# An audio tower: float32 values, gate rows by DMA, and a gate applied to pairs of expert outputs

## The chip, the core and the metric

The kernel runs on one core of a Trainium2 chip. The metric is the device time of one execution in microseconds (us). Engines are named as in the profile: PE is TensorE's matrix multiplication and PEld its weight load, DVE is VectorE, ACT is ScalarE, POOL is GpSimd, and SP is SyncE, which here only starts DMAs.

## What is computed

There are B = 4 sequences of 750 rows and 64 channels. The reference, cut to what matters:

```
# window attention over 9 neighbours
score = einsum(tanh(qry[:, :, None, :] + key + b), v)
h = einsum(x_win, softmax(score))                    # 742 rows are left
# self-attention on LN(LN(h))
q, k, v = split(n @ qkv_w + qkv_b)
attn = softmax(q @ k.T + rel_bias) * scale
h = h + LN2((attn @ v) @ proj_w + proj_b)
# 8 experts, the best two of each row, on n = LN(h)
probs = softmax(n @ gate_w + gate_b)
cw = the two largest probs in their places, else 0
h = h + sum_e cw[:, e] * (gelu(n @ W1[e] + b1[e]) @ W2[e] + b2[e])
```

## The kernel before, in words

The order on every engine is written by hand: each engine has its own program, and the programs meet at semaphores. A sequence has 742 rows, cut into NT = 6 tiles of P = 126, so that a sequence is NP = 756 columns, and a half of it HALF = 378. The execution falls into four stages:

- **0 to 58 us** window attention;
- **58 to 84.1 us** LayerNorms, and q, k and v of all four sequences. In the first part of it POOL prepares split weights and clears a large tile (`cwS`, line 358), while DVE writes normalised rows (line 613);
- **84.1 to 166.8 us** 24 attention tiles, n = 0 to 23. PE transposes the probabilities of tile n (`probs_up`, line 1168), multiplies q and k of tile n+2 (`scores`, through line 977) and sums the values (`values`, line 1182). ACT takes the exponentials (line 922) and copies the transposed probabilities out of PSUM, rounded (`pT_h`, line 930); DVE adds the position bias and takes the maximum (line 645) and subtracts the rounded probabilities from the exact ones (`pT_l`, line 654). PE then takes 12 products a tile, 6 with `pT_h` and 6 with `pT_l`, against values that are kept as two parts side by side (`v_hl`);
- **166.8 to 264.3 us** the experts: 64 steps k, eight halves of a sequence by eight experts. `up(k)` (line 1235) takes two products with the halves `w1_h` and `w1_l` of W1 and a third (line 1243) in which `picker` spreads the row of gates of this expert over 128 partitions. ACT takes the gelu (line 964), DVE multiplies it by the spread gates (line 795), and `down` (line 1252) sums the products with W2 in PSUM over all eight experts, even ones in the upper 64 partitions of the result, odd ones in the lower. PE does this in turns: four `up`, then four `down` of six steps before (LAG = 6, TURN = 4). At the end of a half ACT copies the sum (`y_up`, line 806), PE transposes it (`y_rows`, line 1260) and DVE adds the two parts (`y_down`, lines 783 and 785).

Between attention and experts, each sequence has its second LayerNorm, residual, third LayerNorm and router. These run as numbered parts ("posts") between the tiles and the steps; the tables PE_POST, ACT_POST, DVE_POST and POOL_POST say at which slot each part stands: slots 0 to 23 are attention tiles, and x(k) is expert step k. The router of sequence 0 must be through before expert step 0, that of sequence b before step 16 b. In the router `pick` takes a maximum, compares, ranks and takes a maximum again, twice. Then PE transposes the gates, ACT and DVE store them as a rounded and a remaining part in `cwS`, and PE takes 12 products of them with b2, which go to `h1` as the start of the sum.

PSUM has eight banks. In the experts' stage before, `up` has two (k % 2), the spread gates two, the sums of `down` two (one for a half), the transposed result one and the posts one.

Of the kernel before, what the change touches and what calls it, by code (L numbers as in the profile page):

```python
# [12 lines left out]
WIN = 9  # L13
# [23 lines left out]
TALL = 72  # L37
CWS = (NT - 1) * E + TALL

# [17 lines left out]
def audio_tower(nc, xrow, xcol, w_qry, w_key, tok_v, tok_b, ln1_g, ln1_b, qkv_w, qkv_b, rtable, scale,  # L57
# [5 lines left out]
    with ExitStack() as ctx:  # L63
# [7 lines left out]
        table_ext = nc.dram_tensor("table_ext", (EXT,), F32)  # L71

        def f32(t):
# [20 lines left out]
        wproj = sb("wproj", [C, C])  # L94
        wvp = sb("wvp", [128, C])
# [11 lines left out]
        b2s = sb("b2s", [P, C])  # L107
        b2_h, b2_l = sb("b2_h", [P, C], F32R), sb("b2_l", [P, C], F32R)
        picker = sb("picker", [P, E, H], F32R)
# [7 lines left out]
        qkc_r = sb("qk_cw", [128, 3 * B * NP], F32R)  # L117
# [17 lines left out]
        v_hl = sb("v_hl", [P, B, NT, 2, C], F32R)  # L135
        nmax = sb("nmax", [P, 2])
        pr = xT[0:P, :, :]
        rsum, rinv = sb("rsum", [P, NT]), sb("rinv", [P, NT])
        pT_h, pT_l = sb("pT_h", [P, 2, NP], F32R), sb("pT_l", [P, 2, NP], F32R)

        ob, ol = (qbuf[0:P, n, 0:2 * NT * C].rearrange("p (b i c) -> p b i c", b=2, i=NT) for n in range(2))
        st2, st3 = sb("st2", [P, NT, 6]), sb("st3", [P, NT, 6])
# [10 lines left out]
        cwS = qkc_r[0:P, 2 * B * NP:3 * B * NP]  # L153
        qH = qkc_r[:, 0:B * NP].rearrange("p (b n) -> p b n", b=B)
        qL = [qkc_r[:, (B + b) * NP:(B + b + 1) * NP] for b in range(B)]
        RG, RW = 4, 8
        ge = kbuf.ap().rearrange("p j n -> p (j n)")[:, 0:RG * HALF].rearrange("p (k n) -> p k n", k=RG)
        gw = ts_f[:, 0:RW * HALF].rearrange("p (k n) -> p k n", k=RW)
        ysb = ts_f[:, RW * HALF:(RW + 2) * HALF].rearrange("p (k n) -> p k n", k=2)
        sc_at = (RW + 2) * HALF  # L160
        sc = ts_f[0:P, sc_at:sc_at + 2 * NW].rearrange("p (k n) -> p k n", k=2)
        pick_f = ts_f[0:P, sc_at:sc_at + E * H].rearrange("p (e h) -> p e h", e=E)
# [6 lines left out]
        pad_set, blank_set, ident_set, const_set, edge_set, mask_step, b2_blank = (  # L169
            sem("pad_set"), sem("blank_set"), sem("ident_set"), sem("const_set"), sem("edge_set"),  # L170
            sem("mask_step"), sem("b2_blank"))
# [6 lines left out]
        n3T_mm, lg_mm, lg_read, cwT_mm, b2_mm = sem("n3T_mm"), sem("lg_mm"), sem("lg_read"), sem("cwT_mm"), sem("b2_mm")  # L178
        tokv_in, tanh_w = sem("tokv_in"), sem("tanh_w")
        n1_even, n1_odd = sem("n1_even"), sem("n1_odd")  # L180
# [3 lines left out]
        hT_mm, hS_h, hS_l, k_mm, kS_h, kS_l, v_mm, v_h, v_l = (  # L184
            sem("hT_mm"), sem("hS_h"), sem("hS_l"), sem("k_mm"), sem("kS_h"), sem("kS_l"), sem("v_mm"),
            sem("v_h"), sem("v_l"))
        q_mm, q_h, q_l, s_mm, s_max, p_done = (sem("q_mm"), sem("q_h"), sem("q_l"), sem("s_mm"),
                                               sem("s_max"), sem("p_done"))
        pT_mm, pT_hi, pT_lo, pv_mm = sem("pT_mm"), sem("pT_hi"), sem("pT_lo"), sem("pv_mm")
        rinv_done, o_read, o_bias, var2, h1_done, var3, n3_done = (  # L190
            sem("rinv_done"), sem("o_read"), sem("o_bias"), sem("var2"), sem("h1_done"), sem("var3"),
            sem("n3_done"))
        pool_chain, post_dve, nS_h, nS_l, lg_shift, lg_exp, cw_done, cw_h, cw_l, base_done = (
            sem("pool_chain"), sem("post_dve"), sem("nS_h"), sem("nS_l"), sem("lg_shift"),
            sem("lg_exp"), sem("cw_done"), sem("cw_h"), sem("cw_l"), sem("base_done"))
        up_mm, cb_mm, gelu_done, gw_done, down_mm = (
            sem("up_mm"), sem("cb_mm"), sem("gelu_done"), sem("gw_done"), sem("down_mm"))
        y_copied, yT_mm, y_add, y_sum = sem("y_copied"), sem("yT_mm"), sem("y_add"), sem("y_sum")
# [11 lines left out]
        def x(*slots):  # L210

            return tuple(S0 + n for n in slots)

        PE_POST = by_slot((13.5, 14.5, 15.5, 20.5, 21.5, 23), (19, 20, 21) + x(5, 7, 9), x(11, 13, 15, 27, 29, 36),
                          x(26, 31, 33, 44, 46, 49))

        ACT_POST = by_slot((14, 15, 17, 21, 22), (19, 20, 22) + x(6, 8), x(12, 14, 18, 28, 30),
# [23 lines left out]
        def _(sp):  # L243
# [44 lines left out]
            for r0 in (0, LO):  # L288
                sp.dma_start(b2s[r0:r0 + E, :], b2).then_inc(ffnw_in, 16)
# [1023 lines left out]
```

## Time and profile before

| | us |
|---|---|
| runs of the kernel | 270.48 (median), 267.83, 270.99 |
| the profiled execution | 266.07 |
| its span in the profile | 264.3 |
| PE busy | 224.8 (85%) |
| DVE busy | 187.3 (71%) |
| ACT busy | 133.6 (51%) |
| POOL busy | 66.1 (25%) |
| mean granted clock of TensorE | 0.933 of full speed |

The profile is of one execution, and all stages and rows are times in its span, from 0 to 264.3 us. A matmul's row is a group of neighbouring equal ones: its start, the time from the start of the first to the end of the last, and how many records there are. Matmuls are pipelined, so that the time of a piece of PE's work is read from the start of one row to the start of the next. A plain float32 matmul leaves two records.

### The profile page before, as it was taken

Reading aid. Unit: us, or ns where it says so; the run is one execution under the profiler, and the core shown is the slowest. Engines: PE = TensorE matmul, PEld = TensorE weight load, DVE = VectorE, ACT = ScalarE, POOL = GpSimd, SP = SyncE. Lnnn points to the kernel's source line nnn. Section 1 sums busy time; section 2 is a strip of 40 time slices with the busy share of each in tenths; the row PEclk is TensorE's granted clock in tenths of the full one; section 3 lists DMA queues with packets and bytes.
Section 4 is the critical chain, followed back from the end, with each engine's and each line's share of the span. In section 5 each row is a group of like instructions: output and inputs, shape, how many; then the busy total and the mean of one; then the engine's idle time right before and its main releaser. Section 6 shows DMA issues by size and latency. Waiting matters only on the chain. (4 is left out here: it accounts for less than half of the span.)

```text
span 264.3 us, 4202 instructions
## 1 busy us (share of the span) xinstructions
PE 224.8 (85%) x1424; PEld 176.2 (67%) x1424; DVE 187.3 (71%) x524; ACT 133.6 (51%) x250; POOL 66.1 (25%) x90
## 2 busy tenths in 40 slices
PE   6766889962888899999898698969997998899993
PEld 5332269952888899998798597736563766557651
DVE  3669636489567678989989977875659774585552
ACT  1365732546344666575545436423574565563641
POOL 8000000539500001445725460530704000000000
PEclk9998999999579999999999979768997999799998
DMA  4150530000000000000000000000000100010011
GB/s 131 13 121 11 147 81 4 0 0 1 2 0 0 0 2 1 4 0 2 0 1 2 1 0 4 0 0 0 2 0 1 29 0 2 1 29 2 0 30 29
DMA packets 11911, 4.34 MB, mean 16 GB/s; under 512 B 10356, under 2 KB 11508, under 8 KB 11890
## 3 DMA queue, kind: packets, MB, share of 16 engines
q1 hardware_dynamic: 11410, 4.05, 6.6%
q8 instruction: 11, 0.18, 0.3%
q10 hardware_dynamic: 480, 0.03, 0.1%
q14 instruction: 10, 0.08, 0.1%
HBM read 3.32 MB, written 0.77 MB: 15 GB/s over the span
## 5 line engine op out<-in xcount | busy, mean ns | idle before, releaser
L964 ACT ACTIVATE kbuf<-ps,b1s 128x378 f32<-128x378 f32 x64 | 35.8, 574 | 42.6 <-PE ps L977 42.3
L795 DVE TENSOR_TENSOR ts<-kbuf,ps 128x378 f32<-128x378 f32 x64 | 34.4, 546 | 26.4 <-ACT kbuf L964 25.5
L930 ACT ACTIVATE pT_h<-ps 126x378 fp32r<-126x378 f32 x48 | 20.7, 484 | 26.6 <-PE ps L1168 26.6
L1243 PE MATMUL ps<-qk_cw,picker 126*128 126x378 f32 x64 | 25.2, 394 | 4.2 <-DVE ts L795 4.2
L977 PE MATMUL ps<-hS,w_h 128*128 128x378 f32 x64 | 26.7, 416 | 2.4 <-ACT kbuf L964 2.4
L654 DVE TENSOR_TENSOR pT_l<-ps,pT_h 126x378 fp32r<-126x378 f32 x48 | 24.2, 544 | 5.9 <-ACT pT_h L930 5.6
L1252 PE MATMUL ps<-ts,w2s 128*64 128x378 f32 x128 | 27.6, 555 | 0.0
L1182 PE MATMUL ps<-v_hl,pT_l 126*126 126x128 f32 x144 | 21.8, 282 | 5.0 <-DVE pT_l L654 4.8
L922 ACT ACTIVATE xT<-ts,nmax 126x742 f32<-126x742 f32 x24 | 22.0, 917 | 3.2 <-DVE nmax L645 3.2
L977 PE MATMUL ps<-kS,qk_cw 128*126 128x372 f32 x96 | 22.7, 361 | 0.8 <-DVE v_hl L591 0.8
L1182 PEld LDWEIGHTS ps<-v_hl,pT_l 126*126 126x126 f32 x144 | 18.7, 190 | 6.8 <-DVE pT_l L654 6.4
L645 DVE CUSTOM_DVE_ANT_0 ts<-ps,hankel 126x742 f32<-126x742 f32 x24 | 22.0, 920 | 1.3 <-PE ps L977 1.3
L977 PE MATMUL ps<-hS,w_l 128*128 128x378 f32 x64 | 22.5, 352 | 0.0
L977 PEld LDWEIGHTS ps<-hS,w_h 128*128 128x128 f32 x64 | 12.9, 202 | 14.3 <-issue 10.2
L1168 PE MATMUL ps<-ident,xT 126*126 126x126 f32 x144 | 20.1, 276 | 0.8 <-ACT xT L922 0.8
L1182 PE MATMUL ps<-v_hl,pT_h 126*126 126x128 f32 x144 | 19.9, 275 | 0.3 <-ACT pT_h L930 0.3
L1182 PEld LDWEIGHTS ps<-v_hl,pT_h 126*126 126x126 f32 x144 | 19.5, 195 | 0.9 <-ACT pT_h L930 0.8
L1020 PE MATMUL ps<-ts,v 128*64 128x378 f32 x72 | 14.2, 542 | 6.2 <-ACT ts L838 6.2
L1243 PEld LDWEIGHTS ps<-qk_cw,picker 126*128 126x128 f32 x64 | 13.0, 203 | 9.6 <-DVE ts L795 9.2
L977 PEld LDWEIGHTS ps<-kS,qk_cw 128*126 128x126 f32 x96 | 15.9, 194 | 1.0 <-issue 1.0
L302 DVE TENSOR_TENSOR ts<-qbuf,kbuf 128x765 f32<-128x765 f32 x18 | 16.0, 948 | 0.6 <-ACT kbuf L826 0.6
L838 ACT ACTIVATE ts<-ts 128x2295 f32<-128x2295 f32 (+1 forms) x8 | 13.1, 1636 | 6.2 <-DVE ts L302 6.2
(183 smaller groups left out, 450.4 us busy)
## 6 DMA issues: line engine op xcount, KB each, us to landing
xT<-in_x_columns SPq DMA_DIRECT2D x2, 375.0 KB, 3.5
hankel<-table_ext SPq DMA_DIRECT2D x1, 675.3 KB
xr<-in_x SPq DMA_DIRECT2D x4, 157.5 KB
out<-h SPq DMA_DIRECT2D x4, 157.5 KB
w1s<-in_L_ffn_W SPq DMA_DIRECT2D x2, 256.0 KB
w2s<-in_L_ffn_W SPq DMA_DIRECT2D x1, 256.0 KB
xr<-in_x SPq DMA_DIRECT2D x4, 30.0 KB
out<-h SPq DMA_DIRECT2D x4, 28.0 KB
```

Of the source, the lines that this page charges most:

```text
L302: return eng.tensor_tensor(ts[:, k % TS, r, :].rearrange("p (g i) -> p g i", i=WIN), q, key.to_broadcast([128, GROUPS, WIN]), ALU.add)
L645: nc.vector.tensor_tensor_reduce(out=sc[:, i % 2, :].rearrange("p (h m) -> p h m", h=2), in0=s, in1=bias, scale=-1.0, scalar=BIG, op0=ALU. ...
L654: nc.vector.tensor_tensor(pT_l[:, i % 2, c], ps[0:P, 4 + h, 0:HALF], f32(pT_h[:, i % 2, c]), ALU.subtract).then_inc(pT_lo, 1)
L795: nc.vector.tensor_tensor(gw[:, k % RW, :], ge[:, k % RG, :], ps[:, 2 + k % 2, 0:HALF], ALU.mult).then_inc(gw_done, 1)
L922: nc.scalar.activation(pr[:, i % 2, 0:NW], sc[:, i % 2, :], ACT.Exp, bias=nmax[:, i % 2:i % 2 + 1], scale=-1.0, accum_out=rsum[:, i:i + 1] ...
L930: nc.scalar.activation(pT_h[:, i % 2, HALF * h:HALF * h + HALF], ps[0:P, 4 + h, 0:HALF], ACT.Copy).then_inc(pT_hi, 1)
L964: nc.scalar.activation(ge[:, k % RG, :], ps[:, k % 2, 0:HALF], ACT.Gelu, bias=b1s[:, k % E:k % E + 1]).then_inc(gelu_done, 1)
L977: ins = mm(o, a, b, start=start and n == 0, stop=stop and n == len(pairs) - 1)
L1168: ins = tp(ps[0:P, 4 + m // 3, P * (m % 3):P * (m % 3) + P], pr[:, i % 2, P * m:P * m + P], ident[0:P, 0:P])
L1182: ins = mm(o, pT[:, i % 2, P * m:P * m + P], v_hl[:, b, m, :, :].rearrange("p l c -> p (l c)"), start=(part == 0 and m == 0), stop=(part = ...
L1243: mm(ps[:, 2 + k % 2, 0:HALF], picker[:, e, :], cwS[:, HALF * n:HALF * n + HALF], start=True, stop=True).then_inc(cb_mm, 1)
L1252: mm(ps[side:side + C, 4 + n % 2, 0:HALF], w2s[:, e, :], gw[:, k % RW, :], start=(e < 2), stop=(e >= E - 2)).then_inc(down_mm, 1)
```

## The change

**The values.** The transposed probabilities are copied out of PSUM once, in plain float32, and v is kept in plain float32 too, with the projection's bias added. Three tiles make a group (GT = 3): six products, each with one tile of v as the weights and 378 columns of probabilities, even ones in the upper 64 partitions of the result and odd ones in the lower. ACT copies the result (`sums_out`), and three products with `fold` (two identities on top of each other) add both parts and turn them to rows. The projection and its bias are centred, so that the second LayerNorm needs no mean, and the division by the row's sum becomes a term of its variance (`weight_sums`).

**The router** has 28 DVE parts where there were 34. Its gates are kept whole, and its b2 products are gone. The normalised rows are written by DVE (6 instructions a sequence) and no longer by POOL.

**The experts.** The gate rows of a sequence are written by DMA to DRAM and read back, spread over partitions, as `gb` (`gates(b)`; each of the four reads fills 64 x 4 x 378 elements, 387 KB). The third product of `up` and DVE's multiplication of each gelu are gone. `down` no longer sums over experts: two experts of a pair leave their results in the upper and lower half of a bank, one DVE instruction (`gated`) adds b2 and multiplies by the gates of both, and POOL adds the four pairs of a half (`gather`). `up` has four banks of PSUM, and the gelus eight buffers.

The core of the diff:

```diff
+            def gates(b):
+                for h in range(2):
+                    sp.wait_ge(cw_h, 2 * b + h + 1)
+                    sp.dma_start(bass.AP(gate_rows, b * E * NP + HALF * h, [[NP, E], [1, HALF]]),
+                                 frow[LO * h:LO * h + E, :]).then_inc(gate_out[h], 16)
+                if b == 1:
+                    sp.wait_ge(s_mm, 2 * NT)
+                if b >= 2:
+                    sp.wait_ge(yg_done, E * (b - 1))
+                for h in range(2):
+                    sp.wait_ge(gate_out[h], 16 * (b + 1))
+                    for hf in range(2):
+                        sp.dma_start(gb[b % 2][C * hf:C * hf + C, :, HALF * h:HALF * h + HALF],
+                                     bass.AP(gate_rows, (b * E + hf) * NP + HALF * h,
+                                             [[0, C], [2 * NP, QE], [1, HALF]])).then_inc(gate_in[b % 2][h], 16)
+
+            gates(0)
+            gates(1)
             for b in range(B):
+                if b >= 1 and b + 1 < B:
+                    gates(b + 1)
                 sp.wait_ge(y_sum, 2 * (b + 1))
...
-            nc.gpsimd.memset(f32(cwS[:, :]), 0.0).then_inc(prep_pool, 1)
...
+            def gather(p):
+                n, q = p // QE, p % QE
+                pool.wait_ge(yg_done, p + 1)
+                if q > 1:
+                    pool.wait_ge(yg_chain, (QE - 2) * n + q - 1)
+                ins = nc.gpsimd.tensor_tensor(yg[n % 2][:, 0, :], yg[n % 2][:, 0, :], yg[n % 2][:, q, :], ALU.add)
...
+            def centred(t, mean, steps):
+
+                nc.vector.tensor_reduce(mean, t, AX.X, ALU.add).then_inc(fold_prep, 1)
+                dve.wait_ge(fold_prep, steps)
+                nc.vector.scalar_tensor_tensor(out=t, in0=mean.to_broadcast([t.shape[0], C]), scalar=-1.0 / C, in1=t,
+                                               op0=ALU.mult, op1=ALU.add).then_inc(fold_prep, 1)
...
-                nc.vector.tensor_tensor(pT_l[:, i % 2, c], ps[0:P, 4 + h, 0:HALF], f32(pT_h[:, i % 2, c]),
-                                        ALU.subtract).then_inc(pT_lo, 1)
...
+                    for i in range(NT):
+                        ins = nc.vector.tensor_scalar(n3[b][:, i, :, :],
+                                                      h1[:, b, i, :].unsqueeze(1).to_broadcast([P, 2, C]),
+                                                      ln3[:, 5, i:i + 1], ln3[:, 6, i:i + 1], ALU.mult, ALU.add)
...
-                    nc.vector.tensor_tensor(gw[:, k % RW, :], ge[:, k % RG, :], ps[:, 2 + k % 2, 0:HALF],
-                                            ALU.mult).then_inc(gw_done, 1)
...
+                nc.vector.scalar_tensor_tensor(out=yg[n % 2][:, q, :], in0=ps[:, 4 + p % 2, 0:HALF],
+                                               scalar=b2c[:, q:q + 1], in1=gb[b % 2][:, q, HALF * hf:HALF * hf + HALF],
+                                               op0=ALU.add, op1=ALU.mult).then_inc(yg_done, 1)
...
+            def sums_out(g):
+                act.wait_ge(pv_mm, g + 1)
+                at_least(act, o_mm, g)
+                nc.scalar.activation(oT[:, :], ps[:, 6, 0:GT * P], ACT.Copy).then_inc(oT_ev, 1)
...
+                for m in (2 * p + side for p in pairs for side in range(2)):
+                    side = C * (m % 2)
+                    ins = mm(ps[side:side + C, 6, 0:GT * P], vals[:, b, m, :],
+                             pT[:, g % 2, m, :, :].rearrange("p t n -> p (t n)"), start=(m < 2), stop=(m >= NT - 2))
...
-                mm(ps[:, 2 + k % 2, 0:HALF], picker[:, e, :], cwS[:, HALF * n:HALF * n + HALF],
-                   start=True, stop=True).then_inc(cb_mm, 1)
...
+                at_least(pe, gelu_done, k - 3)
...
+                if k % 2 == 0:
+                    at_least(pe, yg_done, k // 2 - 1)
+                side = C * (k % 2)
+                mm(ps[side:side + C, 4 + k // 2 % 2, 0:HALF], w2s[:, k % E, :], ge[:, k % RG, :], start=True,
+                   stop=True).then_inc(down_mm, 1)
```

PE among the attention tiles, before: one tile, with the transposition (`ident`), the scores and the 12 products with the values.

```order
L1168 MATMUL ps<-ident,xT 126x126 x6
L977 MATMUL ps<-kS,qk_cw 126x372 x4
L1182 MATMUL ps<-v_hl,pT_h 126x128 x6
L1182 MATMUL ps<-v_hl,pT_l 126x128 x6
L1168 MATMUL ps<-ident,xT 126x126 x6
```

PE at the same place now: one group of three tiles.

```order
L1168 MATMUL ps<-ident,xT 126x126 x6
L976 MATMUL ps<-kS,qk 126x372 x4
L1179 MATMUL ps<-pT,vals 64x378 x2
L1168 MATMUL ps<-ident,xT 126x126 x6
L976 MATMUL ps<-kS,qk 126x372 x4
L1179 MATMUL ps<-pT,vals 64x378 x4
L1168 MATMUL ps<-ident,xT 126x126 x6
L976 MATMUL ps<-kS,qk 126x372 x4
L1189 MATMUL ps<-fold,oT 126x64 x3
```

36 products with the values became six, with three to turn them to rows, all of them from tiles of the group before.

PE among the expert steps, a turn without a router's part, before (`hS` holds the normalised rows, `ts` the gated gelus):

```order
L977 MATMUL ps<-hS,w_h 128x378
L977 MATMUL ps<-hS,w_l 128x378
L1243 MATMUL ps<-qk_cw,picker 128x378
L977 MATMUL ps<-hS,w_h 128x378
L977 MATMUL ps<-hS,w_l 128x378
L1243 MATMUL ps<-qk_cw,picker 128x378
L1252 MATMUL ps<-ts,w2s 64x378 x4
```

PE at the same place now (`ts` holds the gelus):

```order
L976 MATMUL ps<-hS,w_h 128x378
L976 MATMUL ps<-hS,w_l 128x378
L976 MATMUL ps<-hS,w_h 128x378
L976 MATMUL ps<-hS,w_l 128x378
L1251 MATMUL ps<-ts,w2s 64x378 x4
L976 MATMUL ps<-hS,w_h 128x378
L976 MATMUL ps<-hS,w_l 128x378
L1259 MATMUL ps<-fold,ts 126x64 x3
```

A third of the matmuls of `up` is gone, `down` stayed, and the transposition at the end of a half became three products with `fold`.

DVE at the last attention tiles now, slots 21 and 22 (`pt` and `pm` are the router's tiles, `n1` the normalised rows, `qbuf` the attention's output and its squares):

```order
L738 SCALAR_TENSOR_TENSOR pt<-pt 126x48
L740 TENSOR_REDUCE pm<-pt 126x6
L710 TENSOR_SCALAR n1<-xr,ln3 126x128 x6
L694 TENSOR_TENSOR qbuf<-qbuf 126x384
L696 TENSOR_REDUCE ln2<-qbuf 126x6
L699 TENSOR_TENSOR ln2<-ln2,rq 126x6
L742 TENSOR_TENSOR pt<-pt,pm 126x48
L744 TENSOR_TENSOR pt<-pt,rank 126x48
```

Between two stretches of the router of sequence 0 there stand now the normalisation of sequence 1 and the squares of sequence 2, which have no forerunner on DVE in this place; 17 of the router's parts of sequence 0 stand in these two slots.

## Rows read from the trace of the kernel before

**Rows 1.** Windows: stretch, us; busy (records) by engine; PEclk; DMA share; GB/s.

```profile
84.10:166.80 82.70, 76.02 (x589) 72.68 (x589) 68.98 (x226) 46.33 (x105) 29.33 (x32) 0.98 0.01 1
166.80:264.30 97.50, 85.99 (x436) 55.19 (x435) 62.14 (x175) 48.33 (x88) 14.81 (x16) 0.91 0.04 9
166.00:180.00 14.00, 10.96 (x42) 7.32 (x41) 10.63 (x30) 4.51 (x8) 5.79 (x6) 0.67 0.00 0
```

**Rows 2.** Timeline of PE, one attention tile: start, us, operation, records [idle before].

```profile
114.08 0.83 PE L1168 MATMUL ps<-ident,xT 126*126 126x126 f32 x6
114.67 0.93 PE L977 MATMUL ps<-kS,qk_cw 128*126 128x372 f32 x4
115.44 0.77 PE L1182 MATMUL ps<-v_hl,pT_h 126*126 126x128 f32 x6
...
116.72 0.83 PE L1168 MATMUL ps<-ident,xT 126*126 126x126 f32 x6
```

**Rows 3.** Timeline of PE, one turn of four expert steps.

```profile
251.15 1.49 PE L1252 MATMUL ps<-ts,w2s 128*64 128x378 f32 x8
252.57 0.44 PE L977 MATMUL ps<-hS,w_h 128*128 128x378 f32 x1
...
253.20 0.34 PE L977 MATMUL ps<-hS,w_h 128*128 128x378 f32 x1
...
253.54 0.33 PE L1243 MATMUL ps<-qk_cw,picker 126*128 126x378 f32 x1
...
255.32 1.49 PE L1252 MATMUL ps<-ts,w2s 128*64 128x378 f32 x8
```

**Rows 4.** Timeline of PE: two small plain float32 products, neighbours.

```profile
42.85 0.38 PE L1075 MATMUL ps<-xr,awE 126*126 126x64 f32 x2
43.07 0.38 PE L1072 MATMUL ps<-xr,awT 126*126 126x64 f32 x2
```

**Rows 5.** Timeline of ACT, one attention tile.

```profile
93.15 0.86 ACT L930 ACTIVATE pT_h<-ps 126x378 fp32r<-126x378 f32 x2 [0.93 <-PE ps L1168]
...
94.70 0.20 ACT L922 ACTIVATION_READ_ACCUMULATOR xT<-ts,nmax 126x1 f32 x1
```

**Rows 6.** Timeline of DVE: one step of the router.

```profile
162.36 0.20 DVE L729 TENSOR_REDUCE pm<-pt 126x6 f32<-126x48 f32 x1
```

**Rows 7.** Lines of ACT: a table load for another function.

```profile
L964 ACT ACT_TABLE_LOAD x3 | 3.8, 1283 | 0.1
```

**Rows 8.** Timeline ahead of the projections: DVE, POOL and PE.

```profile
59.68 6.72 DVE L613 TENSOR_SCALAR n<-h,ln 126x128 f32<-126x128 f32 x6 [0.83 <-POOL ln L350]
...
63.38 2.62 POOL L358 MEMSET qk_cw<- 126x3024 f32 x1
...
67.04 1.01 PE L1035 MATMUL ps<-wqk_h 128*128 128x256 f32 x3 [6.04 <-DVE v_hl L591]
```

**Rows 9.** Tile n: count; ns min/median/max; first and last start; forms.

```profile
L613 DVE TENSOR_SCALAR n<-h,ln x12: 327/342/3978, 52.8 to 66.1; 126x128 f32<-126x128 f32 x12
```

**Rows 10.** Timeline: POOL and DVE at the same time in the experts' stage.

```profile
203.92 1.47 POOL L407 TENSOR_TENSOR n<-qbuf,ln 126x768 f32<-126x768 f32 x1
203.95 1.51 DVE L693 TENSOR_TENSOR pt<-pt,rank 126x48 f32<-126x48 f32 x1
```

**Rows 11.** Tile ts: the multiplication by the gates.

```profile
L795 DVE TENSOR_TENSOR ts<-kbuf,ps x64: 531/548/550, 168.0 to 258.0; 128x378 f32<-128x378 f32 x64
```

**Rows 12.** Lines of POOL: count, busy, mean ns, idle before.

```profile
L384 POOL TENSOR_TENSOR qbuf<-qbuf 126x384 f32<-126x384 f32 x4 | 4.0, 1009 | 47.2 <-DVE qbuf L669 47.2
```

**Rows 13.** Timeline, the end: the last products and the first store.

```profile
257.79 1.66 PE L1252 MATMUL ps<-ts,w2s 128*64 128x378 f32 x8
...
261.39 0.33 SPq L292 DMA_DIRECT2D out<-h  x1
```

**Rows 14.** DMA issues: count, KB each, median us from issue to landing.

```profile
xT<-in_x_columns SPq DMA_DIRECT2D x2, 375.0 KB, 3.5
...
wqkv<-in_L_attn_qkv_w SPq DMA_DIRECT2D x2, 48.0 KB, 2.9
```

More of the change, by code:

```diff
@@ L37 @@
 TALL = 72
+GT = 3
+NG = B * NT // GT
 CWS = (NT - 1) * E + TALL
+QE = E // 2
+LAG, TURN = 6, 4
 def at_least(eng, sem, value):
@@ L717, in post @@
                                             ALU.subtract).then_inc(nS_l, 1)
-                elif part == 12:
+                elif part == 11:
                     dve.wait_ge(lg_mm, b + 1)
@@ L1171, in probs_up, with values, values_rows @@
                         ins.then_inc(pT_mm, 1)
[L1173 to L1184 removed]
+            def values(g, *pairs):
+                b = g // 2
+                pe.wait_ge(pT_ev, 2 * GT * (g + 1))
+                at_least(pe, o_read, g)
+                for m in (2 * p + side for p in pairs for side in range(2)):
+                    side = C * (m % 2)
+                    ins = mm(ps[side:side + C, 6, 0:GT * P], vals[:, b, m, :],
+                             pT[:, g % 2, m, :, :].rearrange("p t n -> p (t n)"), start=(m < 2), stop=(m >= NT - 2))
+                if m == NT - 1:
+                    ins.then_inc(pv_mm, 1)
+            def values_rows(g):
+                pe.wait_ge(oT_ev, g + 1)
+                if g == 0:
+                    pe.wait_ge(fold_set, 1)
+                for t in range(GT):
+                    ins = mm(ps[0:P, 6, C * t:C * t + C], oT[:, P * t:P * t + P], fold[:, :], start=True, stop=True)
+                ins.then_inc(o_mm, 1)
             last_post = []
@@ L1208, in post @@
                     ins.then_inc(lg_mm, 1)
-                elif step < 5:
+                else:
                     pe.wait_ge(cw_done, b + 1)
@@ L1214, in post @@
                     ins.then_inc(cwT_mm, 1)
-                else:
-                    pe.wait_ge(cw_l, 2 * b + 2)
-                    for i in range(NT):
-                        c = cwS[:, NP * b + P * i:NP * b + P * i + P]
-                        ins = split_mm(ps[0:P, 7, C * i:C * i + C], [(c, b2_h[:, :]), (c, b2_l[:, :])])
-                    ins.then_inc(b2_mm, 1)
             scores(0)
@@ L1229, in _ @@
                     post(b, step)
-                values(n)
+                if n % GT == 0 and n >= 2 * GT:
+                    values_rows(n // GT - 2)
+                if n % GT == 1 and n > GT:
+                    values(n // GT - 1, 0)
+                if n % GT == 2 and n > GT:
+                    values(n // GT - 1, 1, 2)
                 for b, step in PE_POST.get(n, ()):
```

465 lines of the change are left out of this document (207 added, 258 removed).

## The prediction

> **What bounds the kernel now.** I read the windows by stage first, for the engine that is busiest in each, then timelines of PE, then the waits. In the attention stage PE is busy for 76.0 of 82.7 us, and in the experts' stage for 86.0 of 97.5, with DVE at 69 and 62 and ACT at half [rows 1]. The timelines say the same: a tile takes PE 2.64 us from one transposition to the next (0.59 for it, 0.77 for the scores, 1.28 for the twelve products with the values), and no row names an idle time [rows 2]. A quiet turn of four expert steps takes 4.17 us, 1.42 of it the four `down`; here too one product follows the other [rows 3]. So PE bounds both stages, and what it no longer does counts in full until another engine or a wait takes its place. That is the argument, and its weak point.
>
> **Attention, −15.3 us.** Of 82.7 us, 24 × 2.64 = 63.4 are tiles; 19.3 are the start, router products and waits. For a group of three tiles PE now does three transpositions and scores, 3 × 1.36 = 4.08; six plain float32 products of 378 columns; three with `fold`. The same kind of product (64 columns of weights, 378 columns, neighbours in different halves of the partitions) is `down`: four in 1.42, so 0.355 each [rows 3], 2.13 for six. A product with `fold` I take at 0.22, the distance of two plain float32 products of 64 columns [rows 4], 0.66 for three, and 0.2 for changes between kinds. That is 7.07 a group and 56.5 for eight, against 63.4. What of the 19.3 is left I count anew: a start of 3.1 us as now, less 1.5 for the first two scores, which lie in it; 2.5 for the five router products of sequence 0; 2.0 because the first four tiles, which have no values yet, are bound by ACT (copies and exponential 1.55, read 0.20, some 1.85 with gaps [rows 5], against 1.36 for PE); and 4.8 of waits. Of these, 1.5 go to slots in which DVE's parts outlast a tile, and 3.3 to PE at slot 22.5, where it waits for the gates: in slots 21 and 22 DVE has 17 router steps of 0.20 [rows 6], which I take at 0.24 with the gap, 4.1 us, and between them the six normalisations (1.6 to 2.1 [rows 9]) and the squares (three times the columns of a normalisation, so some 0.8, and two small steps: 1.2), with two tiles' maxima beside. Sum 67.4, −15.3. The removed subtraction frees DVE, which had been close behind PE, so that it costs nothing more elsewhere. If a chain through ACT and DVE holds every tile at the old 2.64, this part shrinks to −8; if no slot waits, it is −20.
>
> **Experts, −19.4 us.** An `up` pair takes 0.34 (253.20 to 253.54, before the gate product starts [rows 3]). A turn is four of them with 0.1 for the first, 1.46, four `down` 1.42 and a change 0.07, together 2.95 to 3.0; I take 2.97. 16 turns are 47.5. Eight `y_rows` at 0.66 are 5.3, router products of three sequences 7.5 as in the attention, the last group's rows 0.7: 61.0 in all. Can others follow 0.74 us a step? ACT's gelus were hidden in 48.3 busy us of 97.5 [rows 1]; at 0.57 a gelu it has 0.17 spare, and four banks let PE run three steps ahead. DVE has one `gated` for two steps; its nearest row is the old multiplication with one operand in PSUM, 0.55 [rows 11], so 0.27 a step, where it had 0.55. POOL has three additions of 128 x 378 in eight steps, priced by an addition of 126 x 384 at 1.0 [rows 12], 0.38 a step. Each is below 0.74, and I add stalls for the places where they are not free: 4.2 at the start, where the router of sequence 1 runs on DVE while its expert steps begin; 2.0 for table loads at 1.28 [rows 7], two about each exponential in this stage, of which three remain; 3.0 for DVE when router steps stand ahead of `gated` and POOL holds it up (next paragraph); 2.0 for `y_rows` waiting for POOL's last addition. That is 72.2. The end: from the last `down`'s start to the end there were 6.5 us, 2.9 of them from the first store on [rows 13]; now `gated` with its hand-over 0.75, POOL's addition 1.2, `fold` products 0.7, the final addition 0.35 and 2.9 of stores follow the `down`, which is in the turns: 5.9. Sum 78.1 against 97.5: −19.4. Bounds: −24 without any stall; −8 if DVE and POOL together hold a step at 1.0 us.
>
> **The shared port.** A DVE step of the router on 126 x 48 took 1.51 us where a POOL instruction of 1.47 ran at its start [rows 10], against 0.20 for a free step of the same size [rows 6]. In front of the projections six normalisations took 6.72 us, with one of 3.98 against a median of 0.34, over the very time of POOL's clearing [rows 8, 9]. But the multiplication that reads PSUM was never held, 531 to 550 ns in all 64 [rows 11]. `gated` has its first operand in PSUM and its second in SBUF, as that had. So the additions on POOL should hurt only the router's steps and normalisations in this stage, and they are in the 3.0. The Trainium skill, "GPSIMD Engine Reference", section "Specifications", says that GpSimd shares SBUF interfaces with VectorE and contends with DVE instructions that have two SBUF inputs or run in a 2-port mode. By that `gated`, with one SBUF input, goes free and the sum stays; rows 8 to 11 agree on all four counts, the rule only warns that each addition can stop a router step for its whole length.
>
> **In front, −2.1 us.** POOL's clearing of `cwS` (2.62) is gone, and PE had waited 6.04 for the rows written meanwhile [rows 8]: −2.6. DVE gets two reductions and two small steps to centre the projection, +1.0 in a stage where it is in the chain, and ACT loses its copy of v, −0.5.
>
> **Gate rows, 0 us.** Two writes and four reads a sequence on SP's queue, past which only the stores come. The nearest rows: 375 KB in 3.5 us, 48 KB in 2.9 [rows 14]. Written rows land 3 us after the copy; four reads of 387 KB at the first row's rate take another 4 to 7 side by side. The first `gated` is due some 8 us after the last copy of gates of sequence 0, later ones have 8 and more us. I take nothing, and keep the far bound for the rivals.
>
> **Clock, +3 us.** From 166 to 180 us, where PE was busy 11 of 14 us, the granted clock was 0.67 [rows 1], between the levels 1.2 and 2.4 GHz. PE will be idle more at that joint, since it waits there for the last router; I add 3 us for a like stretch.
>
> **Sum.** 264.3 − 2.1 − 15.3 − 19.4 + 3 = 230.5 span; with the 1.8 us between the span and the profiled execution's 266.07, 232.3. That execution lies 1.66% under the median of the runs, so × 270.48 / 266.07: **236 us**, 0.87 of before. Its own range is 224 to 248: no stalls in either stage and no slow clock in one direction (−5, −5, −3), the −8 bound of the experts' stage in the other (+11).
>
> **Rivals.**
> - *The values' products don't pair.* If two products in different halves don't run side by side in the values, each takes the 0.71 that a pair takes [rows 3]: +2.1 a group, +17 us, 253. For it: the contraction has 126 partitions, `down`'s 128. Against it: all else is the same form as [rows 3]. Chance 0.06. The Trainium skill, "FP8 and Floating Point Precision", "TensorE Precision Notes", gives true float32 four passes through the array; an estimate from that and the upper clock level is 4 × 378 / 2.4 = 0.63 us for one product; the row's 0.355 says that pairs share the time, and by the page alone the group would be 1.6 longer.
> - *DVE and POOL become the bound of the experts.* `gated`, held by POOL after all, would be 1.5 as the held step was, instead of 0.55, and a bank of `down` comes free only through it; at 1.0 us a step the 64 steps take 64 where I have 47.5, less the 3.0 of stalls that are counted already: +13.5, 250. For it: [rows 8, 10]. Against: [rows 11]. Chance 0.13.
> - *Attention stays bound by a chain.* The maximum, exponential, transposition and copy of one tile follow each other, and one tile ahead is computed; if a tile stays at 2.64 instead of 2.36 the stage gains 24 × 0.28 = 7 less, 243. For it: ACT alone needs 1.75 of 2.36 a tile [rows 5], DVE has long parts. Chance 0.12.
> - *Gates come late.* If each sequence's reads land 3 us after their use, +12, 248. For it: a read takes the same DRAM row 64 times. Chance 0.09.
> - *Slower than before.* The reads run at the lowest rate of the rows, 48 KB in 2.9 us, 17 GB/s [rows 14]: the 1.55 MB of a sequence then take up to 91 us, against 19.5 us of experts a sequence. Above about 80 GB/s that is hidden; below about 50 each sequence takes 31 us or more and waits 11.5, 34 us in three, and the gain is gone: 270, and 275 and above at lower rates. For it: reads of rows of 1.5 KB over 64 partitions. Against it: 375 KB in 3.5 us. Chance 0.03.
>
> **Chances.** Forecast 0.57, the others 0.06, 0.13, 0.12, 0.09, 0.03. The range 221 to 253 reaches over the rivals' times and a little below the forecast's; the last rival, two rivals at once, and costs I have not seen are the 2 in 10 outside. About 2% is what a measurement can tell here, 265 to 276: two rivals at once (0.05, out of their shares) end there. Faster 0.92, same 0.05, slower 0.03.
>
> **What will show it.** Right: transposition to transposition 2.3 to 2.4 us in the values' tiles, six products in about 2.1; a quiet turn near 3.0; `gated` between 0.53 and 0.6 beside POOL's additions; reads landing before the first `gated` of their sequence; no idle time of PE named after SP's queue. Wrong: idle PE named after `gated` or after POOL, or after ACT's copies in most tiles; a granted clock near 0.5 over tens of us; `up` slower than 0.34 a pair, since ACT then sets the pace.

## The result, and the profile after

| us | before | after |
|---|---|---|
| median of the runs | 269.15 | 253.66 |
| profiled execution, span | 264.3 | 254.1 |
| start to the first attention scores | 84.1 | 84.0 |
| to the last transposition of probabilities | 77.5 | 62.1 |
| to the first product of the experts (the joint) | 5.2 | 17.2 |
| to the start of PE's last row of `down` (four products before, two after) | 91.0 | 82.6 |
| to the end | 6.5 | 8.2 |

The ratio is 0.948, with an interval of 0.944 to 0.952. The change is faster, 15.5 us of the 34 that were forecast; 253.66 lies 0.7 above the range. Executions of one kernel differ by some us here, mostly through the clock in the window stage, which took 58 to 66 us in the profiles below although its work stayed; so I compare stages. Medians are of all runs, and a ratio, where one is given, is of the fast runs of both kernels. In the table the attention tiles bring what was forecast for the whole stage, and the joint gives 12 us of it back. The joint before is the time between these two rows of PE in the kernel before:

```profile
161.62 0.83 PE L1168 MATMUL ps<-ident,xT 126*126 126x126 f32 x6
...
166.80 0.42 PE L977 MATMUL ps<-hS,w_h 128*128 128x378 f32 x1
```

The windows of the changed kernel answer to [rows 1]; columns as there. The first is the attention with the joint, the second the experts to the end, the third and fourth the experts' first and last part, and the row in a fence of its own the joint alone.

```profile
83.98:163.32 79.34, 66.14 (x409) 45.38 (x409) 42.18 (x129) 46.46 (x108) 15.56 (x16) 0.89 0.07 15
163.32:254.10 90.78, 72.60 (x384) 46.12 (x382) 45.65 (x139) 48.43 (x87) 28.78 (x32) 0.88 0.32 66
...
163.32:226.00 62.68, 50.69 (x264) 32.59 (x264) 36.00 (x121) 36.96 (x65) 18.11 (x21) 0.86 0.30 61
226.00:246.00 20.00, 19.73 (x114) 12.19 (x116) 8.35 (x16) 11.47 (x23) 8.13 (x10) 1.00 0.48 98
```

```profile
146.10:163.30 17.20, 10.76 (x38) 4.86 (x38) 5.65 (x18) 2.33 (x5) 4.13 (x4) 0.52 0.30 66
```

While PE has work it is as busy as before (19.7 of 20 us at the end); in the joint and the first 60 us of the experts it waits, and the granted clock is 0.52 and 0.86 of full speed. PE's timeline in the quiet tiles and turns, which answer to [rows 2, 3], shows that the products cost what was said:

```profile
99.71 1.49 PE L1179 MATMUL ps<-pT,vals 126*64 126x378 f32 x8
101.13 0.86 PE L1168 MATMUL ps<-ident,xT 126*126 126x126 f32 x6
...
103.14 0.81 PE L1168 MATMUL ps<-ident,xT 126*126 126x126 f32 x6
...
110.46 0.81 PE L1168 MATMUL ps<-ident,xT 126*126 126x126 f32 x6
...
225.87 1.49 PE L1251 MATMUL ps<-ts,w2s 128*64 128x378 f32 x8
...
228.88 1.49 PE L1251 MATMUL ps<-ts,w2s 128*64 128x378 f32 x8
```

Four products with the values take 1.42, a group of three tiles 7.32 (forecast 7.07), a turn of experts 3.01 (2.97). And the joint, PE alone:

```profile
146.10 0.98 PE L1168 MATMUL ps<-ident,xT 126*126 126x126 f32 x6 [1.72 <-ACT pT L924]
151.81 0.82 PE L1219 MATMUL ps<-ident,cws 126*72 126x126 f32 x3 [4.73 <-DVE cws L758]
152.56 2.79 PE L1179 MATMUL ps<-pT,vals 126*64 126x378 f32 x8
155.28 0.84 PE L1219 MATMUL ps<-ident,cws 126*72 126x126 f32 x3
157.29 1.51 PE L1189 MATMUL ps<-fold,oT 128*126 128x64 f32 x6 [1.17 <-ACT oT L931]
159.34 4.05 PE L1179 MATMUL ps<-pT,vals 126*64 126x378 f32 x12 [0.54 <-DVE qbuf L673]
163.32 0.61 PE L976 MATMUL ps<-hS,w_h 128*128 128x378 f32 x1
```

PE waits 4.73 us for the gates of sequence 0, and after that every product takes about twice its time: four with the values 2.72 instead of 1.42. These four and the last group's six stand behind this wait in PE's queue, though they need nothing from it. At its end DVE's router is held by POOL besides (DVE above, POOL below, the same stretch); such a step takes 0.20 to 0.21 alone:

```profile
149.80 0.79 DVE L755 TENSOR_TENSOR pt<-pt,pm 126x48 f32<-126x48 f32 x1
...
150.63 1.04 DVE L758 TENSOR_TENSOR cws<-pt 126x48 f32<-126x48 f32 x1
```

```profile
150.60 0.99 POOL L401 TENSOR_TENSOR qbuf<-qbuf,g2b 126x384 f32<-126x384 f32 x1
```

The other rows that the prediction named: `gated` and POOL's additions by tile, and the reads of the gates from issue to landing:

```profile
L784 DVE SCALAR_TENSOR_TENSOR ts<-ps,b2c,gb x8: 599/610/612, 177.2 to 227.4; 128x378 f32<-128x378 f32 x8
```

```profile
L413 POOL TENSOR_TENSOR ts<-ts x12: 853/857/1002, 180.0 to 242.0; 128x378 f32<-128x378 f32 x12
```

```profile
DMA to landing us min/median/max: 4.0/6.2/8.0
```

No `gated` was held (613 ns at most in all 32), and none waited for a read.

### The profile page after: what moved, and what is told of

It reads as the page before. It is cut to its first block, busy times and chain, and to the rows that moved or that the text cites. A ratio compares the mean times of both kernels' runs of the same rounds, so it can differ in the third digit from the quotient of the medians.

```text
span 254.1 us, 3566 instructions
## 1 busy us (share of the span) xinstructions
PE 203.5 (80%) x1192; PEld 141.7 (56%) x1192; DVE 142.5 (56%) x396; ACT 131.9 (52%) x248; POOL 59.7 (23%) x84
## 4 chain that ended last, share of the span: by engine, by line
PE 54%; DVE 26%; issue 8%; ACT 7%; POOL 2%; DMA 1%; POOLq 0%; SPq 0%; DVEq 0%; ACTq 0%
PE ps L976 17%; PE ps L1251 8%; PE ps L1179 6%; PE ps L1168 6%; DVE ts L327 5%; PE ps L1219 2%; PE ps L1259 2%; PE ps L1072 2%; DVE n L625 2%; ACT pT L924 2%; DVE n L710 2%; PE ps L1075 2%; ACT ts L835 2%; PE ps L1189 2%; PE ps L1020 2%
## 5 line engine op out<-in xcount | busy, mean ns | idle before, releaser
L966 ACT ACTIVATE ts<-ps,b1s 128x378 f32<-128x378 f32 x64 | 33.4, 576 | 23.6 <-PE ps L976 23.5
L1168 PEld LDWEIGHTS ps<-ident,xT 126*126 126x126 f32 x144 | 15.4, 141 | 14.7 <-ACT xT L916 10.1
L976 PE MATMUL ps<-kS,qk 128*126 128x372 f32 x96 | 22.0, 352 | 0.8 <-DVE vals L599 0.8
L1179 PE MATMUL ps<-pT,vals 126*64 126x378 f32 x96 | 21.8, 571 | 0.7 <-DVE qbuf L673 0.5
L924 ACT ACTIVATE pT<-ps 126x378 f32<-126x378 f32 x48 | 20.3, 474 | 0.8 <-PE ps L1168 0.8
L413 POOL TENSOR_TENSOR kbuf<-kbuf 128x378 f32<-128x378 f32 x12 | 10.8, 900 | 25.3 <-DVE kbuf L784 24.8
L413 POOL TENSOR_TENSOR ts<-ts 128x378 f32<-128x378 f32 x12 | 10.8, 903 | 21.8 <-DVE ts L784 21.5
L976 PEld LDWEIGHTS ps<-kS,qk 128*126 128x126 f32 x96 | 15.4, 188 | 0.9 <-issue 0.9
L1251 PEld LDWEIGHTS ps<-ts,w2s 128*64 128x64 f32 x128 | 8.5, 151 | 11.7 <-issue 9.4
L1219 PE MATMUL ps<-ident,cws 126*72 126x126 f32 x24 | 6.0, 381 | 11.0 <-DVE cws L758 10.8
```

What stands on the lines that cost most here:

```text
L413: ins = nc.gpsimd.tensor_tensor(yg[n % 2][:, 0, :], yg[n % 2][:, 0, :], yg[n % 2][:, q, :], ALU.add)
L924: nc.scalar.activation(pT[:, g % 2, 3 * h:3 * h + 3, t, :], ps[0:P, 4 + h, 0:HALF].rearrange("p (m n) -> p m n", n=P), ACT.Copy).then_inc( ...
L966: nc.scalar.activation(ge[:, k % RG, :], ps[:, k % 4, 0:HALF], ACT.Gelu, bias=b1s[:, k % E:k % E + 1]).then_inc(gelu_done, 1)
L976: ins = mm(o, a, b, start=start and n == 0, stop=stop and n == len(pairs) - 1)
L1168: ins = tp(ps[0:P, 4 + m // 3, P * (m % 3):P * (m % 3) + P], pr[:, i % 2, P * m:P * m + P], ident[0:P, 0:P])
L1179: ins = mm(ps[side:side + C, 6, 0:GT * P], vals[:, b, m, :], pT[:, g % 2, m, :, :].rearrange("p t n -> p (t n)"), start=(m < 2), stop=(m > ...
```

## The experiments

Theory A: PE's waits for the routers cost their length and, through the granted clock behind them, about as much again; it is the order of work in the engines' queues that makes them. Its rivals differ by place: a chain that holds whatever the clock does, POOL and DVE holding each other up in the experts, and ACT or DVE as bounds there. Times in brackets are medians; the changed kernel has 253.66. The diffs are against the changed kernel, if nothing else is said, and cut (`...`).

**e1_warm** (251.94, ratio to before 0.934, 0.927 to 0.940). Filling products on PE:

```diff
+                    if b == 0 and step == 3:
+                        stay_warm(7, 34)
                     pe.wait_ge(cw_done, b + 1)
...
+                if n == B * NT - 1:
+                    pe.wait_ge(lg_read, 1)
+                    stay_warm(7, 10)
                 probs_up(n)
```

> The changed kernel, with 10 more products (128 x 256, into the routers' idle bank) on PE ahead of the transposition of tile 23 and 34 ahead of its wait for the gates of sequence 0, so that PE is not idle there. In the changed kernel PE idles 1.72 and 4.73 us at these places, and then runs at a granted clock of 0.5 until the experts begin: its 18 products with the values take 9.6 us there where the quiet groups need 0.355 each, 6.4. Theory A (the idle time costs twice, the second time through the clock): the products and the fold products run at full clock, 4 to 5 us less than the changed kernel. Rival B (the order of the work binds: router on DVE, then copy, then bank 6): PE waits for DVE and ACT all the same, less than 1 us.

PE's timeline:

```profile
147.96 4.32 PE L1035 MATMUL ps<-wqk_h 128*128 128x256 f32 x34
153.01 0.52 PE L1221 MATMUL ps<-ident,cws 126*72 126x126 f32 x3 [0.73 <-DVE cws L758]
153.46 1.49 PE L1179 MATMUL ps<-pT,vals 126*64 126x378 f32 x8
...
157.95 2.13 PE L1179 MATMUL ps<-pT,vals 126*64 126x378 f32 x12 [0.54 <-DVE qbuf L673]
160.01 0.44 PE L976 MATMUL ps<-hS,w_h 128*128 128x378 f32 x1
```

The gates come as late (5.6 us after the start of the last transposition, 5.7 in the changed kernel), but what follows runs at full speed: the joint is 12.6 instead of 17.2. So 4.6 us of the joint are the clock, as A said. The expectation miscounted: not 18 products but ten stood there, in 6.7 us (2.72 and 3.98) instead of 3.6. The medians differ by 1.7 only; in this profile the window stage was 4 us longer and the projections 2.8 shorter, neither of which the edit touches.

**e2_order** (251.73, 0.925, 0.915 to 0.935). The normalisation of sequence 1 and the squares of sequence 2 behind the router of sequence 0:

```diff
-                           (15,) * 3 + (19,) * 5 + (21,) + x(0, 1)
+                           (15,) * 3 + (19,) * 5 + (22,) + x(0, 1)
-                           (21,) * 3 + x(2) * 5
+                           (22,) * 3 + x(2) * 5
```

> The changed kernel, with the normalisation of sequence 1 and the squares of sequence 2 moved behind the 17 router steps of sequence 0 on DVE. Theory A (PE waits at the joint for this chain of DVE): the gates come 2.9 us earlier (1.63 + 1.27, what stands between the steps now), so 2.5 to 4 us less. Rival B (what was moved is wanted right behind it, by the first steps of the experts): within 1 us.

```profile
149.75 0.84 PE L1168 MATMUL ps<-ident,xT 126*126 126x126 f32 x6 [1.73 <-ACT pT L924]
151.25 0.82 PE L1219 MATMUL ps<-ident,cws 126*72 126x126 f32 x3 [0.67 <-DVE cws L758]
152.00 2.78 PE L1179 MATMUL ps<-pT,vals 126*64 126x378 f32 x8
```

PE's wait falls from 4.73 to 0.67 and the joint to 11.8. That is more than the 2.9 expected, since the last two router steps no longer meet POOL's instructions: they take 0.21 each instead of 0.79 and 1.04. Four products still take 2.7: the clock has fallen all the same, behind waits of 1.73 and 0.67. The whole agrees in sign only (1.9 by the medians), since the window stage of its profile was 7 us longer.

**e3_ups** (248.05, 0.917, 0.908 to 0.926). The last values in a bank of their own, ahead of the rows of the group before; the gates' transpositions behind the third and fourth expert step:

```diff
-                at_least(pe, o_read, g)
+                if g < NG - 1:
+                    at_least(pe, o_read, g)
...
-            values_rows(NG - 2)
-            values(NG - 1, 0, 1, 2)
+            values(NG - 1, 0, 1, 2)
+            values_rows(NG - 2)
...
-        PE_POST = by_slot((16, 18, 20, 22.5, 23), x(0, 1, 3, 7, 8), x(10, 11, 14, 21, 22)
+        PE_POST = by_slot((16, 18, 20) + x(2, 3), x(4, 5, 7, 10, 11), x(12, 13, 16, 21, 22)
```

> The order of e2_order, and PE no longer waits for the gates of sequence 0 ahead of the experts: the last group's values go to bank 5, right behind those of the group before, and the two transpositions of the gates stand behind expert steps 2 and 3; the router of sequence 1 stands 2 to 3 steps later. The joint (transposition of tile 23 to first up) takes 20.7 us in the changed kernel. Theory A: it shrinks to 8 to 11 us and the whole by 7 to 10. Rival B (DVE's work, or the gates' way through DRAM, binds from there on, and what PE has gained it loses at the first gated): less than 3.

```profile
149.75 0.83 PE L1168 MATMUL ps<-ident,xT 126*126 126x126 f32 x6 [1.72 <-ACT pT L924]
150.51 3.40 PE L1180 MATMUL ps<-pT,vals 126*64 126x378 f32 x20
...
154.52 0.42 PE L976 MATMUL ps<-hS,w_h 128*128 128x378 f32 x1
```

The joint takes 4.8 us, less than before the change, 12.4 less than in the changed kernel; about 0.9 of that are the gates' transpositions, which now stand in the experts. (The expectation's 20.7 is counted from the transposition of tile 22; so counted it is 8.3 now.) The wait of 1.72 is that of e2_order, but with ten products right behind it the clock stays at 1.00. The whole falls by 5.6, not 7 to 10: the experts take 86.1 instead of 82.6, since PE now meets the router of sequence 1:

```profile
174.22 0.81 PE L1220 MATMUL ps<-ident,cws 126*72 126x126 f32 x3 [7.62 <-DVE cws L758]
```

A and B are both right in part: the joint was order, and 3.5 of the gain are lost at the next router.

**e4_nogather** (249.02, 0.925, 0.918 to 0.931). POOL's additions are left out, so the output lacks three pairs of four.

```diff
-                if (k - S0 - LAG) % 2 == 1 and 0 <= p < KC // 2 and p % QE:
-                    gather(p)
...
-                pe.wait_ge(y_acc, n + 1)
+                pe.wait_ge(yg_done, QE * (n + 1))
```

> The changed kernel without POOL's 24 additions of the pairs: only the first pair of each half goes into the sum. Theory A (the additions are hidden but for the last): 2 to 3.5 us less, 2.1 of it the wait for POOL at the end, the rest router steps on DVE that an addition held up. Rival R3 (POOL and DVE hold each other up all along the experts' stage): 6 us or more.

```profile
160.70:241.00 80.30, 69.83 (x374) 44.52 (x373) 42.70 (x137) 48.49 (x87) 7.20 (x8) 0.91 0.35 73
```

The experts take 80.3 instead of 82.6 and the end 6.3 instead of 8.2, 4.2 together, and joint and tiles are the same to 0.01. That is between both expectations: the end is worth 1.9, where PE in the changed kernel waits for POOL's last addition, and all that POOL's additions held up in the experts' stage 2.3. It is not what made the stage long. The wait at the end, in the changed kernel:

```profile
248.89 1.41 PE L1259 MATMUL ps<-fold,kbuf 128*126 128x64 f32 x6 [2.11 <-POOL kbuf L413]
```

**e5_spread** (243.62, 0.894, 0.885 to 0.903). e3_ups with the later routers spread; the row of sequence 1, against e3_ups:

```diff
-                           (15,) * 3 + (19,) * 5 + (22,) + x(0, 1) + x(5) * 3 + x(6) * 5 + x(7) * 5 + x(8) * 4,
+                           (15,) * 3 + (19,) * 5 + (22,) + x(5, 6) + x(8) * 3 + x(9) * 4 + x(10) * 4 + x(11) * 3
+                           + x(12) * 3,
```

> The kernel of e3_ups, with the routers of sequences 1 to 3 spread: their last 17 steps on DVE stand in five slots of three or four, with a gated between them, instead of in 17 between two gated, and PE's two transpositions of their gates 3 to 5 expert steps later. Nothing is left out. In e3_ups PE waits 7.62, 4.02 and 0.92 us for these gates and the experts' stage is longer than in the changed kernel. Theory A (DVE's bunched router steps stand ahead of gated in its queue, PE's transposition of the gates stands ahead of its next products, and each waits for the other): the three waits go, and 8 to 12 us with them. Rival B (the experts are slow because POOL and DVE hold each other up, or because ACT's gelus set the pace): within 3 us of e3_ups.

The experts fall from 86.1 to 82.4, the whole by 4.4. The wait of 7.62 became 2.70, that of 4.02 is gone; but a wait of 2.0 us for the second half of sequence 1's rows stayed, with a granted clock of 0.57 from 160 to 164 us:

```profile
160.50 0.86 PE L1208 MATMUL ps<-ident,n 126*128 126x126 f32 x3 [2.02 <-DVE hS L721]
...
164.35 0.44 PE L979 MATMUL ps<-hS,w_h 128*128 128x378 f32 x1
```

A's direction, under half of its size.

**e6_front** (252.74). POOL's splitting of W1 out of DVE's way, ahead of the projections:

```diff
-            for half in (slice(0, E // 2), slice(E // 2, E)):
-                low = split(w1_h[:, half, :], w1_l[:, half, :], w1s[:, half, :])
...
             pool.wait_ge(h0_off, B)
+            for half in (slice(0, E // 2), slice(E // 2, E)):
+                low = split(w1_h[:, half, :], w1_l[:, half, :], w1s[:, half, :])
```

> The changed kernel, with POOL's splitting of W1 (four instructions, 3.75 us) moved behind the normalisations ahead of the projections, to where POOL had nothing to do. There six normalisations on DVE took 4.42 us beside these instructions, 1.62 without POOL elsewhere, and PE waited 3.88. Theory A (POOL still holds DVE there; the clearing that was taken away was only a part of it): PE's wait shrinks by 2.5 and the whole by 2 to 4 us. Rival B (the stage ends with another chain, ACT's rows or POOL's addition of the bias): less than 1.

The first fence is the changed kernel, the second e6_front, DVE's normalisations and the product that waits for what follows them:

```profile
60.36 4.42 DVE L625 TENSOR_SCALAR n<-h,ln 126x128 f32<-126x128 f32 x6 [0.84 <-POOL ln L365]
...
65.56 1.01 PE L1035 MATMUL ps<-wqk_h 128*128 128x256 f32 x3 [3.88 <-DVE vals L599]
```

```profile
64.87 1.65 DVE L625 TENSOR_SCALAR n<-h,ln 126x128 f32<-126x128 f32 x6 [0.85 <-POOL ln L365]
...
67.30 0.63 PE L1035 MATMUL ps<-wqk_h 128*128 128x256 f32 x3 [1.12 <-DVE vals L599]
```

The clearing was only one of POOL's works there; without the splitting the six take 1.65 and PE's wait falls by 2.8. From the first projection to the first scores it is 18.8 us instead of 25.2, at a clock of 0.91 instead of 0.73. In e4_nogather, which does not touch this stage, it took 21.3 at 0.92, so that 2.5 are the wait; whether the edit raised the clock too is not shown. The whole shows none of it beyond its scatter (246.0 to 253.9).

**e7_warmall** (249.12). e1_warm, and filling products at the other routers:

```diff
+                    if step == 3:
+                        stay_warm(7, (34, 18, 18, 6)[b])
...
```

> The kernel of e1_warm, with 18, 18 and 6 more such products ahead of PE's waits for the gates of sequences 1, 2 and 3. Theory A (a good part of what the experts' stage lost was the clock that falls after each wait): 3 us less than e1_warm. Rival B (PE and DVE hold each other up in order, whatever the clock): within 1 us of e1_warm.

The experts, e7_warmall and the changed kernel:

```profile
156.00:233.70 77.70, 70.64 (x417) 47.73 (x418) 44.42 (x137) 48.08 (x87) 26.29 (x30) 0.97 0.39 79
```

```profile
163.30:246.00 82.70, 70.43 (x376) 44.78 (x376) 44.34 (x137) 48.43 (x87) 26.24 (x30) 0.89 0.34 70
```

The stage is 5 us shorter, with 42 products more in it. By 34 in 4.32 these take 5.3, so that the kernel's own work is 65.3 at 0.97 and 70.4 at 0.89: 5.1 us are the clock. The median is 2.8 under e1_warm's, as A said, but a scatter of 243 to 252 would hide or make that much. The joint, filled as in e1_warm, took 13.6 here at 0.92, so that the filling gave back 3.6 of the 4.6.

**e8_best** (242.54, 0.897, 0.892 to 0.902) puts e5_spread, e6_front, some filling and `gated` ahead of the router's steps together; **e9_after** (257.44, 0.954, 0.948 to 0.960) is the changed kernel beside it.

```diff
+                if k >= LAG and k % 2 == 0 and k < KC + LAG:
+                    gated((k - LAG) // 2)
                 for b, part in DVE_POST.get(S0 + k, ()):
                     post(b, part)
-                if k >= LAG and k % 2 == 0 and k < KC + LAG:
-                    gated((k - LAG) // 2)
...
```

> What the experiments so far point to, in one: the joint and the spread routers of e5_spread, POOL's splitting of W1 behind the normalisations as in e6_front, gated ahead of the router's steps in each slot of DVE, and 16, 8 and 4 filling products ahead of PE's waits for the gates of sequences 1 to 3. By the stages of the profiles: the joint 12 us shorter than in the changed kernel, the projections 6, the experts 3 to 5 by the clock and the order. Theory A (the pieces lie one behind the other and add up): 20 to 23 us under the changed kernel, 231 to 235. Rival B (the granted clock falls elsewhere when PE works more densely, or DVE's in-order queue takes back what PE gains): 238 or more.

> The changed kernel once more, on the chip of e8_best, as the measure for it. Theory A: 252 to 256, attention tiles 62.1, joint 17, experts 82 to 83, and what differs between executions lies in the window stage, which neither change touches. Rival B (the joint's length is an accident of one execution): a joint under 14.

e9_after repeats the changed kernel's stages (62.1, 15.9, 81.5), so the joint is no accident; its granted clock was 0.69 there, where the first profile had 0.52 and 17.2, and the clock's part in it 3.3 instead of 4.6. Its median is 1.4 above what was expected and 3.8 above the 253.66 of the same kernel, so that medians taken at different times which differ by less than that prove nothing alone. e8_best is 15 us under it, with a joint of 4.8 and projections of 17.6; the experts grew to 86.9, as rival B has it. The longest slow stretch stands at one place:

```profile
151.43 0.89 PE L1208 MATMUL ps<-ident,n 126*128 126x126 f32 x3 [2.02 <-DVE hS L721]
...
155.51 0.61 DVE L787 SCALAR_TENSOR_TENSOR ts<-ps,b2c,gb 128x378 f32<-128x378 f32 x1 [4.13 <-DMA gb<-gate_rows]
```

```profile
143.40:151.00 7.60, 4.38 (x30) 3.43 (x28) 3.94 (x19) 6.08 (x11) 5.03 (x5) 0.97 0.06 20
151.00:164.00 13.00, 12.32 (x41) 7.38 (x41) 6.03 (x20) 5.12 (x8) 5.47 (x8) 0.50 0.55 111
```

In the 7.6 us before, PE is busy for 4.4, and its last wait is 2 us; then it works 12.3 of 13 us, all at the lower clock level. In e8_best the reads of the gates end a wait of DVE for the first time, and they do so in the two runs that follow (3.0 and 2.9).

**e10_fill** (247.08) and **e11_fill2** (239.61, 0.876, 0.869 to 0.882) take e5_spread with e6_front's move, fill this wait and that for the gates of sequence 1, and differ in where the sums of sequence 3 stand on DVE (first the filling, then this row of e11_fill2 against e10_fill):

```diff
+                if b == 1 and step == 1:
+                    pe.wait_ge(o_read, 2 * B)
+                    stay_warm(6, 14)
...
-                           x(13) * 3 + x(15) * 5 + x(18, 29, 30)
+                           x(10) * 3 + x(18) * 5 + x(25, 29, 30)
```

> The kernel of e5_spread with POOL's splitting of W1 moved as in e6_front, the third LayerNorm's sums of sequences 2 and 3 moved out of the way of sequence 1's normalised rows on DVE, and filling products on PE at two waits of sequence 1: 14 ahead of its second transposition of rows and 20 ahead of the transposition of its gates. In e8_best the experts took 86.9 us at a mean granted clock of 0.88, in e7_warmall 77.7 at 0.97, with PE busy for 71 us in either but for the filling. Theory A (the experts' stage is long because of PE's waits of 2 us, and most of that by the clock after them): the granted clock of the stage rises to 0.95 or more, the stage falls to 76 to 79, the whole to 232 to 236. Rival B (the stage is held by DVE's and ACT's own queues, and the clock is only its sign): the clock rises, and the stage stays over 81.

> The kernel of e10_fill with the third LayerNorm's sums of sequence 3 three slots later on DVE, behind the normalised rows of sequence 2, which PE waits for; in e10_fill they stood ahead of these and waited for POOL, PE waited 6.2 us for them, and the granted clock was 0.5 for some 12 us after that, after it had been 1.0 from the first expert step to this wait. Theory A (a wait of PE costs its own length and about as much again through the clock): the wait goes and the slow stretch with it, the experts fall from 88.7 to 76 to 79 us, the whole by 9 to 12 us to 231 to 235 in the better executions. Rival B (the clock falls in this stage anyway, for want of work on PE as a whole): the wait goes, but the stage stays over 81.

In e10_fill the first 26 us of the experts run at full clock, and then PE waits 6.25 for DVE, which I had put behind POOL; the stage takes 88.7:

```profile
144.70:171.00 26.30, 21.07 (x140) 15.76 (x138) 14.00 (x48) 16.42 (x29) 9.45 (x11) 1.00 0.37 76
171.00:187.00 16.00, 10.29 (x37) 7.49 (x39) 8.89 (x34) 3.34 (x7) 6.46 (x8) 0.57 0.39 75
```

(The expectation of e10_fill put PE's own work at 71 us in e7_warmall and e8_best; less the filling it is 65.3 and 73.3.) In e11_fill2 this wait is gone, and the kernel is the fastest of all, 30 us under before; but the stage is not under 81:

```profile
144.40:226.80 82.40, 71.10 (x426) 48.61 (x427) 47.85 (x138) 49.27 (x89) 29.76 (x34) 0.98 0.42 84
```

The clock is 0.98, and the stage still takes 82.4, with PE idle for 11.3 in pieces of up to 2.1 us: at transpositions that wait for ACT and DVE, at `down` behind `gated`. That is the rival of e10_fill, for which the clock was only the sign of a stage held by the queues of DVE and ACT; e11_fill2's own rival has the time right and the reason wrong, since the clock did not fall. Clock and waits are two costs. Which of these small waits hang together was not tried further.

## Why the prediction was wrong

The profiled span is 254.1 where 230.5 was forecast: 2.0 us too many in front, 11.9 in the attention with the joint and 12.7 from there to the end, less the 3 set down for the clock.

- **PE bounds, and its removed work counts.** Right. 0.355 for a product of the values, a group of 7.32 against 7.07, a turn of 3.01 against 2.97. The rivals of products that don't pair and of tiles held at 2.64 (2.44 measured) fell.
- **Attention, −15.3; measured −3.4** (82.7 to 79.3). The step that failed is the 4.8 us of waits at its end. The chain was named rightly (17 router steps, six normalisations and squares between them), but it was priced as one wait of 3.3 us. It was a wait of 4.73; then two waits of 1.17 and 0.54 because the last values use the bank that the rows of the group before have to leave; and 4.6 of clock (e1_warm), for which the clock's term had 3. What stood behind the waiting instruction in PE's queue was not asked: ten products of the values needed nothing from the gates, and with them ahead the joint takes 4.8 (e3_ups). A group missed by 0.25, 2.0 in eight, and the first four tiles, 8.9 instead of 7.4, by 1.5.
- **Experts, −19.4; measured −6.7.** The idle time was priced rightly: 11.2 of stalls, and 12.3 of 82.7 us are idle. Too small were the work, 65.3 us at nearly full clock where I had 61.0, and the clock, 5.1 (e7_warmall), which the term of 3 does not cover beside the joint. At 0.97 some of the 65.3 is clock still; by an estimate, 0.03 of 77.7, up to 2.3. Where the rest of the missing work lies stays open. The end is 8.2 where 5.9 was forecast: POOL's last three additions follow each other, where one was counted (2.11 of wait for them).
- **Clock, +3.** This term failed most. It was taken as one stretch like that of before; it was 4.6 us in the joint and 5.1 behind the routers' waits in the experts. The waits were priced and the speed of what follows them was not. The Trainium skill, "TensorE: Matmul & The Clock Gate", section "What's actually happening", says that the lower rate is the default and that activity lifts it, which agrees with the joint's 0.52 as it is and 1.00 when filled (e1_warm). It puts the penalty of the ramp to the upper rate at under 1% of a typical kernel's span; here the joint alone lost 4.6 of 254 us, 1.8%.
- **In front, −2.1; measured −0.1.** The clearing was taken for the whole cause. POOL's splitting of W1 holds DVE there too (e6_front), and PE's wait fell from 6.04 to 3.88 only; then the clock was 0.73 over the projections, 0.80 before. That nothing at all was left of the gain is chance: in four other runs with the same code there (e1_warm, e2_order, e4_nogather, e9_after) the stage from the first projection to the first scores took 21.3 to 22.4 at 0.85 to 0.92, here 25.2, before 26.0.
- **The shared port.** Right about `gated`, 599 to 613 ns, a little above the 0.53 to 0.6 that was named; the additions cost 4.2 in all (e4_nogather), 1.9 of them at the end. Rival 2 fell.
- **Gate rows, 0.** Right: 4.0 to 8.0 us to landing, no wait in the changed kernel.
- **Rivals.** None of them was this case: each had one engine or transfer as the bound, and what happened was the forecast's own stall and clock terms, both too small.

## What to carry to other kernels

When work is taken from the engine that bounds a stage, price what its queue meets at the stage's seam: which instruction waits, what stands behind it that could go first, and at what clock that will run. In these traces PE's idle time cost 1.4 to 1.7 times its length (12.3 idle us and 5.1 of clock in the experts, 6.4 and 4.6 in the joint). Moving the wait behind independent products and spreading a helper's steps gave 12 us in the joint, at no cost in the experts (e5_spread), where filling the wait gave 4.6.

## What was not expected of the hardware

The clock can stay low for long after a short wait: in e8_best 2.0 us without work, then 12.3 busy us of 13 at 0.50. Behind the same wait at the same place (2.02) in e5_spread it was back at full speed within 4 us, and behind 1.72 us in e3_ups it did not fall at all; what decides this is not shown. And the same window stage took 58.1 to 66.2 us in the profiles; its granted clock differed, and what decides that is open.
